# Rstd of the last four groups: one ScalarE root for two of them, a shared pow for the other two

## The diff under test

Groups 12 and 13 now share one pow on GpSimd, and their shift is made on VectorE (`late_shift`). For groups 14 and 15 there is no pow: ScalarE takes the root of var + eps of both groups at once, and VectorE forms rstd = 0.5/std + 0.5 * std/var, a Newton step, from a reciprocal of the root and one of the variance. The blocks of groups 11 to 15 are dealt out anew over the three engines. A Sqrt of one column stands on ScalarE right behind the last gate.

```diff
--- before.py
+++ after.py
@@ -27,15 +27,16 @@
 MASKS = 4
 VALS = 3
 WHOLE_STORES = 12
-PAIRED = 12
+SHIFTS = 12
+ROOTS = 14
 LO_ROW = 32
 STEEP = 1024.0
 
 
-NORM_POOL = {(15, 1): (2,)}
-NORM_ACT = {(11, 0): (0, 1), (11, 1): (2, 3), (12, 0): (0, 1), (12, 1): (2, 3), (13, 0): (0, 1), (13, 1): (2, 3),
-            (15, 1): (3,)}
-NORM_DVE = {(14, 0): (0, 1), (14, 1): (2, 3), (15, 0): (0, 1)}
+NORM_POOL = {(11, 0): (), (11, 1): (3,), (12, 0): (0, 1), (12, 1): (), (13, 0): (0, 1), (13, 1): (2,), (14, 0): (),
+             (14, 1): (2,), (15, 0): (), (15, 1): (2,)}
+NORM_ACT = {(11, 0): (0, 1), (11, 1): (2,), (12, 1): (2, 3), (13, 1): (3,), (14, 1): (3,), (15, 1): (3,)}
+NORM_DVE = {(14, 0): (0, 1), (15, 0): (0, 1)}
 
 
 def gnn_resnorm_kernel(nc, x, adj, w_fwd, w_bwd, w_loop, wg_fwd, wg_bwd, wg_loop,
@@ -78,6 +79,10 @@
         rstd = sb("rstd", [128, GROUPS, GB], F32)
         neg_mean = sb("neg_mean", [128, GROUPS, GB], F32)
         shift = sb("shift", [128, GROUPS, GB], F32)
+        std = sb("std", [128, 2, GB], F32)
+        inverse = sb("inverse", [128, 2, GB], F32)
+        inverse_var = sb("inverse_var", [128, 2, GB], F32)
+        half_ratio = sb("half_ratio", [128, 2, GB], F32)
 
         row_steep = sb("row_steep", [128, GROUPS], F32)
         row_max = sb("row_max", [128, 1], F32)
@@ -146,6 +151,11 @@
         neg_ready = sem("neg_ready")
         rstd_ready = sem("rstd_ready")
         shift_ready = sem("shift_ready")
+
+        std_ready = sem("std_ready")
+        inverse_ready = sem("inverse_ready")
+        inverse_var_ready = sem("inverse_var_ready")
+        half_ratio_ready = sem("half_ratio_ready")
         o_pool = sem("o_pool")
         o_act = sem("o_act")
         o_dve = sem("o_dve")
@@ -190,7 +200,7 @@
             eng.sem_inc(waits_apart, 1)
 
         def norm_pool(g, i):
-            return NORM_POOL.get((g, i), () if g > 10 else (2 * i, 2 * i + 1))
+            return NORM_POOL.get((g, i), (2 * i, 2 * i + 1))
 
         def norm_act(g, i):
             return NORM_ACT.get((g, i), ())
@@ -200,11 +210,10 @@
 
         def unit(g):
 
-
-            return g // 2 + 1 if g < PAIRED else PAIRED // 2 + g - PAIRED + 1
+            return g // 2 + 1
 
         def of_unit(tile, g):
-            return tile[:, g // 2 * 2:g // 2 * 2 + 2, :] if g < PAIRED else tile[:, g:g + 1, :]
+            return tile[:, g // 2 * 2:g // 2 * 2 + 2, :]
 
         def through(of, g, i):
 
@@ -300,7 +309,7 @@
             def make_rstd(g):
                 pool.wait_ge(var_ready, unit(g))
                 pool.tensor_tensor(of_unit(rstd, g), of_unit(var_eps, g),
-                                   minus_half[:, 0:2 if g < PAIRED else 1, :], ALU.pow).then_inc(rstd_ready, 1)
+                                   minus_half[:, :, :], ALU.pow).then_inc(rstd_ready, 1)
 
             def make_shift(g):
                 pool.wait_ge(neg_ready, unit(g))
@@ -309,8 +318,7 @@
                     .then_inc(shift_ready, 1)
 
             def normalise(g, i):
-
-                pool.wait_ge(shift_ready, unit(g) - (g > 14))
+                pool.wait_ge(shift_ready, unit(g))
                 for b in norm_pool(g, i):
                     ts = pool.tensor_scalar(rows[:, g, b, :], rows[:, g, b, :], rstd[:, g, b:b + 1],
                                             shift[:, g, b:b + 1], ALU.mult, ALU.add)
@@ -326,13 +334,12 @@
             make_shift(10)
             normalise(10, 0)
             normalise(10, 1)
+            normalise(11, 1)
             make_rstd(12)
-            make_shift(12)
-            make_rstd(13)
-            make_shift(13)
-            make_rstd(14)
-            make_rstd(15)
-            make_shift(15)
+            normalise(12, 0)
+            normalise(13, 0)
+            normalise(13, 1)
+            normalise(14, 1)
             normalise(15, 1)
 
             pool.wait_ge(general_ready, 1)
@@ -517,8 +524,7 @@
                                accum_out=row_steep[:, g:g + 1]).then_inc(mask_ready, 1)
 
             def normalise(g, i, only=None):
-
-                act.wait_ge(shift_ready, unit(g) - (g > 14))
+                act.wait_ge(shift_ready, unit(g))
                 for b in norm_act(g, i) if only is None else norm_act(g, i)[only:only + 1]:
                     a = act.activation(rows[:, g, b, :], rows[:, g, b, :], ACT.Identity,
                                        bias=shift[:, g, b:b + 1], scale=rstd[:, g, b:b + 1])
@@ -543,11 +549,17 @@
 
             normalise(11, 0, 0)
             make_gate(LAST)
+
+            act.activation(warm[:, :], ident[:, 0:1], ACT.Sqrt)
             normalise(11, 0, 1)
             normalise(11, 1)
-            for g in (12, 13):
-                normalise(g, 0)
-                normalise(g, 1)
+            normalise(12, 1)
+            normalise(13, 1)
+
+            act.wait_ge(stats_ready, GROUPS)
+            act.activation(std[:, :, :], stats[:, ROOTS:, :, 2], ACT.Sqrt, bias=EPS,
+                           scale=1.0 / D).then_inc(std_ready, 1)
+            normalise(14, 1)
             normalise(15, 1)
 
             act.wait_ge(o_pool, through(norm_pool, LAST, 1))
@@ -610,18 +622,44 @@
                 st.then_inc(stats_ready, 1)
 
             def scale_var(g):
-                dve.wait_ge(stats_ready, g // 2 * 2 + 2 if g < PAIRED else g + 1)
+                dve.wait_ge(stats_ready, g // 2 * 2 + 2)
                 dve.tensor_scalar(of_unit(var_eps, g), of_unit(stats[:, :, :, 2], g), 1.0 / D, EPS,
                                   ALU.mult, ALU.add).then_inc(var_ready, 1)
                 dve.tensor_scalar(of_unit(neg_mean, g), of_unit(stats[:, :, :, 1], g), -1.0, 0.0,
                                   ALU.mult, ALU.add).then_inc(neg_ready, 1)
 
             def normalise(g, i):
-                dve.wait_ge(rstd_ready, unit(g))
+
                 for b in norm_dve(g, i):
                     ts = dve.tensor_scalar(rows[:, g, b, :], rows[:, g, b, :], stats[:, g, b, 1:2],
                                            rstd[:, g, b:b + 1], ALU.subtract, ALU.mult)
                 ts.then_inc(o_dve, 1)
+
+            def late_var(g):
+                dve.wait_ge(stats_ready, g + 2)
+                dve.tensor_scalar(of_unit(var_eps, g), of_unit(stats[:, :, :, 2], g), 1.0 / D, EPS,
+                                  ALU.mult, ALU.add).then_inc(var_ready, 1)
+
+            def late_shift(g):
+                dve.wait_ge(rstd_ready, unit(g))
+                dve.scalar_tensor_tensor(out=of_unit(shift, g), in0=of_unit(stats[:, :, :, 1], g), scalar=-1.0,
+                                         in1=of_unit(rstd, g), op0=ALU.mult, op1=ALU.mult).then_inc(shift_ready, 1)
+
+            def invert_var(g):
+                dve.wait_ge(var_ready, unit(g))
+                dve.reciprocal(inverse_var[:, :, :], of_unit(var_eps, g)).then_inc(inverse_var_ready, 1)
+
+            def root_to_rstd(g):
+
+                dve.wait_ge(std_ready, 1)
+                dve.reciprocal(inverse[:, :, :], std[:, :, :]).then_inc(inverse_ready, 1)
+                dve.wait_ge(inverse_var_ready, 1)
+                dve.scalar_tensor_tensor(out=half_ratio[:, :, :], in0=std[:, :, :], scalar=0.5,
+                                         in1=inverse_var[:, :, :], op0=ALU.mult, op1=ALU.mult).then_inc(half_ratio_ready, 1)
+                dve.wait_ge(inverse_ready, 1)
+                dve.wait_ge(half_ratio_ready, 1)
+                dve.scalar_tensor_tensor(out=of_unit(rstd, g), in0=inverse[:, :, :], scalar=0.5,
+                                         in1=half_ratio[:, :, :], op0=ALU.mult, op1=ALU.add).then_inc(rstd_ready, 1)
 
             copy_lo(0)
             copy_lo(1)
@@ -634,21 +672,22 @@
                 copy_lo(g + 2)
                 if g >= 1:
                     measure(g - 1)
-
             make_vals(14)
             make_y(13)
-            scale_var(12)
             measure(13)
             make_vals(15)
+            late_var(12)
             make_y(14)
-            scale_var(13)
             measure(14)
+
             make_y(15)
-            scale_var(14)
+            late_shift(12)
             measure(15)
-            scale_var(15)
+            late_var(ROOTS)
+            invert_var(ROOTS)
+            root_to_rstd(ROOTS)
+            late_shift(ROOTS)
             normalise(14, 0)
-            normalise(14, 1)
             normalise(15, 0)
 
             dve.wait_ge(mask_ready, GROUPS)
```

## The program it belongs to

```python
# x: [64, 128, 128], adj: [64, 128, 128] int
h = x @ W_loop.T
g = h @ Wg_loop.T
vals = (h + b_loop) * sigmoid(g + bg_loop)
out = einsum('bnm,bmd->bnd', swapaxes(adj, -1, -2) == 1, vals)
y = x + relu(out)
m = mean(y, axis=-1); v = var(y, axis=-1)
return (y - m) / sqrt(v + 1e-5)
```

## Baseline

| | |
|---|---|
| time, median of three runs | 60.15 us |
| the profiled execution | 60.14 us, span of its instructions 58.1 us |
| PE (TensorE) busy | 49.8 us, 86% |
| DVE (VectorE) busy | 46.4 us, 80% |
| ACT (ScalarE) busy | 48.4 us, 83% |
| POOL (GpSimd) busy | 36.7 us, 63% |
| pow, 128x4, in the tail | 1.01 us |
| stores in the tail | 8 of 128 KB behind 51.5 us |

### Profiler output for the unedited kernel

One profiled execution on the slowest core, in us unless ns is written; L12 is line 12 of the kernel. 1 busy time (PEld: TensorE's weight loads), 2 busy tenths in 40 slices (PEclk: granted clock), 3 DMA queues, 4 the chain that ended last, 5 costly groups with the idle time before them and its releaser, 6 DMA issues.

```text
span 58.1 us, 1317 instructions
## 1 busy us (share of the span) xinstructions
PE 49.8 (86%) x397; PEld 47.6 (82%) x397; DVE 46.4 (80%) x114; ACT 48.4 (83%) x97; POOL 36.7 (63%) x74
## 2 busy tenths in 40 slices
PE   3999999999999999999999999999999999420100
PEld 3479699999999999999999999999999998510000
DVE  0036409299999998999999899989998999999720
ACT  0833969999999999899999998999999899799400
POOL 6300000000007899989998999999899989889800
PEclk9999999999999999999999999999999999999555
DMA  0569899999999999999999999706601460396594
GB/s 0 140 181 322 236 295 307 292 292 285 295 277 301 287 253 274 255 292 328 317 294 313 330 311 290 217 4 181 180 17 48 133 181 0 102 257 181 167 259 123
DMA packets 25711, 12.80 MB, mean 220 GB/s; under 512 B 868, under 2 KB 25704, under 8 KB 25704
## 3 DMA queue, kind: packets, MB, share of 16 engines
q1 hardware_dynamic: 24760, 12.26, 77.1%
q10 hardware_dynamic: 944, 0.46, 2.8%
HBM read 8.52 MB, written 4.19 MB: 219 GB/s over the span
## 4 chain that ended last, share of the span: by engine, by line
PE 73%; DVE 15%; POOL 4%; issue 2%; ACT 1%; DVEq 0%; POOLq 0%; ACTq 0%
PE hg_ps L383 23%; PE sum_ps L398 18%; PE xT_ps L377 12%; PE hg_ps L388 11%; PE hg_ps L356 4%; POOL rstd L302 4%; DVE vals L597 3%; DVE rows L602 3%; DVE rows L622 3%; DVE stats L608 2%; ACT gate L508 1%; DVE xT_lo L590 1%; DVE var_eps L614 1%; PE xT_ps L412 1%; PE hg_ps L367 1%
## 5 line engine op out<-in xcount | busy, mean ns | idle before, releaser
L302 POOL TENSOR_TENSOR rstd<-var_eps,minus_half 128x8 f32<-128x8 f32 (+1 forms) x10 | 13.8, 1388 | 15.7 <-DVE var_eps L614 15.6
L315 POOL TENSOR_SCALAR rows<-rows,rstd,shift 128x128 f32<-128x128 f32 x45 | 19.6, 453 | 0.7
L398 PE MATMUL sum_ps<-vals,mask 128*128 128x128 f32 x128 | 17.0, 275 | 0.7 <-DVE vals L597 0.7
L383 PE MATMUL hg_ps<-wcat_hi,xT_hi 128*128 128x256 f32 x64 | 17.2, 302 | 0.1
L398 PEld LDWEIGHTS sum_ps<-vals,mask 128*128 128x128 f32 x128 | 15.6, 192 | 0.9 <-issue 0.9
L383 PE MATMUL hg_ps<-wcat_lo,xT_hi 128*128 128x256 f32 x64 | 15.9, 281 | 0.0
L500 ACT ACTIVATE hg_ps<-bias_f 128x1024 f32<-128x1024 f32 x15 | 15.6, 1039 | 0.0
L590 DVE TENSOR_TENSOR xT_lo<-xT_ps,xT_hi 128x512 fp32r<-128x512 f32 x16 | 10.9, 681 | 2.6 <-ACT xT_hi L494 2.6
L597 DVE TENSOR_TENSOR vals<-hg_ps,gate 128x512 f32<-128x512 f32 x16 | 11.1, 691 | 2.3 <-ACT gate L508 2.1
L383 PEld LDWEIGHTS hg_ps<-wcat_hi,xT_hi 128*128 128x128 f32 x64 | 12.1, 189 | 0.5 <-issue 0.5
L383 PEld LDWEIGHTS hg_ps<-wcat_lo,xT_hi 128*128 128x128 f32 x64 | 12.1, 189 | 0.0
(11 more groups left out here) (41 smaller groups left out, 23.6 us busy)
## 6 DMA issues: line engine op xcount, KB each, us to landing
adj_sb<-in_adj SPq DMA_DIRECT2D x16, 256.0 KB, 5.2
rows<-in_x SPq DMA_DIRECT2D x15, 256.0 KB, 5.4
out<-rows SPq DMA_DIRECT2D x12, 256.0 KB, 3.2
out<-rows SPq DMA_DIRECT2D x7, 128.0 KB, 1.9
rows<-in_x ACTq DMA_DIRECT2D x1, 256.0 KB, 3.0
out<-rows ACTq DMA_DIRECT2D x1, 128.0 KB, 2.0
wg_nat<-in_L_gnn_Wg_loop ACTq DMA_DIRECT2D x1, 64.0 KB, 2.2
w_nat<-in_L_gnn_W_loop SPq DMA_DIRECT2D x1, 64.0 KB, 2.1
```

What stands on the lines that cost most here:

```text
L302: pool.tensor_tensor(of_unit(rstd, g), of_unit(var_eps, g), minus_half[:, 0:2 if g < PAIRED else 1, :], ALU.pow).then_inc(rstd_ready, 1)
L315: ts = pool.tensor_scalar(rows[:, g, b, :], rows[:, g, b, :], rstd[:, g, b:b + 1], shift[:, g, b:b + 1], ALU.mult, ALU.add)
L383: pe.matmul(hg_ps[g % 2][:, b, :, :], xT_hi[:, g % 2, b * N:(b + 1) * N], w[:, :, :], start=False, stop=True, skip_group_check=True)
L398: mm = pe.matmul(sum_ps[g % 2][:, b, :], mask[:, g % MASKS, b, :], vals[:, g % VALS, b, :], start=True, stop=True)
```

## Forecast, written ahead of the run

The prediction took the kernel as bound by its tail: rstd, the scaling of groups 12 to 15 and the store queue behind them. Later last issue, 0.4, plus crowded stores, 0.2, made about +0.6 us: 60.7 us, range 60.3 to 61.2.

## On the chip

Slower: a run takes 1.3% more time than it did.

The changed kernel takes 60.97 us, the median of 17 runs (60.37 to 62.6), against 60.13 (59.83 to 60.47) in 17 runs of the kernel before. The ratio is 1.0128, 95% interval 1.0103 to 1.0153: about 0.8 us slower.

The account below looks back on a forecast made before the run.

Parts of the forecast that it names:

- The stores decide: At the kernel's end, the queue of stores outlasts the scaling blocks; SyncE's last issue comes at 55.75 us, where it was 55.34.
- The second half of 13 can leave at 54.4, then issues 0.45 apart: In the store tail, GpSimd's five blocks of 0.44 us from 52.15 free that store; SyncE then issues groups 14 and 15.
- Up to 0.2 for eight stores that press together: Behind 53.1 us, eight stores of 128 KB close together were said to add up to 0.2 us to the time.
- sum of 0.6 us: Forecast loss of the whole kernel: 0.4 us plus 0.2 us for closely packed stores, about 0.6 us slower.
- The root waits behind the blocks of 12 and 13: On ScalarE, three blocks of 0.4 us from 52.15 delay the root to 53.4, though its statistics lay ready at 52.8.
- 0.65 for the VectorE steps: After the root for groups 14 and 15, VectorE's small dependent operations take 0.65 us, giving their shift at 54.35 us.
- The table load falls into an idle stretch: On ScalarE, the one added table load was claimed to fall where the engine has nothing to do.
- The way to the other side: Strongest counter-case in the tail: root does not wait, queue drains faster, scaling ends by 54.9, time 59.8 us; faster 0.07.

## Afterwards

### Why the prediction was right, and which of its steps were off

The prediction was 60.7 us (60.3 to 61.2) with slower at 0.80; the kernel took 60.97 us against 60.13, ratio 1.0128. Direction and main mechanism were right. Four steps were off: the distance of the last issues, the added term of 0.2 us, the time of the VectorE steps and the place of the table load. The sizes of the sum partly made up for each other, so that it came as near as it did is in part luck.

**The main cause.** The change makes the rstd of groups 12 and 13 later: one shared pow of 1.64 us has to wait for the statistics of 13, and the shift is then made on VectorE behind the last residual add. Their scaling starts 1.5 us later, counted from the last product (2.86 against 1.38 us), and the first of the last eight 128 KB stores leaves 1.56 us later (3.84 against 2.28). SyncE then issues these stores one right behind the other, 0.43 to 0.59 us apart, but only 0.68 us of it is made up: SyncE's last issue is 0.88 us later (6.93 against 6.05), and the span ends 2.76 us behind it as before (2.77). With 12 and 13 scaled early, by another group's rstd, the kernel took 59.94 us where the kernel before took 59.97 on the same chip (ratio 0.9991), so the whole loss was gone. That kernel also had the rstd of 14 and 15 0.65 us earlier, since ScalarE no longer had blocks of 12 and 13 in front of the root; the late groups 12 and 13 cost by both ways. With the shared pow and its dealing of blocks alone undone and the root kept, it took 60.12 us (ratio 1.0050): of the 0.77 us that the change's ratio stands for, 0.47 go with the shared pow and 0.30 stay. In the trace the 0.30 hang on the dealing too: the second half of 13 leaves 0.25 later than before the change, held by GpSimd's blocks, and the first store of 14 follows it without waiting for the root chain.

**The stores decide: right.** The prediction said that the engines' blocks end earlier than the queue is empty. With the root chain taken out, so that the blocks of 14 and 15 were ready early, the kernel took 60.91 us: nothing gained. With half the bytes in the last eight stores it took 59.83 us, about 1.0 us less (ratio 0.9963).

**The second half of 13 can leave at 54.4, then issues 0.45 apart: the first part right, the second the term that was mis-sized.** GpSimd's five blocks took 2.18 us and ended 5.11 us after the last product; 54.4 had stood for 5.12. But SyncE was at work on the issue before until 54.97: the store left 0.25 later, and the three issues behind it took 1.57 us, not 1.35. Together these are the 0.47 by which SyncE's last issue came later than forecast (0.88 us, where 0.41 had been said). In the kernel before, the first four stores stood 0.77 apart, held by their blocks, and the last three gaps were 0.41, 0.52 and 0.53, already more than 0.45 in the mean. With all of them back to back they stand 0.43 to 0.59 apart, 0.51 on average (3.09 us for six gaps).

**Up to 0.2 for eight stores that press together, as a later landing: wrong place.** The last landing did not move: SyncE's last store lands 2.3 us behind its issue in both kernels, and the span ends 2.76 against 2.77 us behind it. What closer stores cost shows in the gaps between the issues. So the sum of 0.6 us came near 0.8 with one term too small and one that wasn't there.

**The root waits behind the blocks of 12 and 13: right.** The last statistics end at 53.26, ScalarE makes the root at 53.74, once its three blocks are through, 4.03 us after the last product where 4.1 had been forecast.

**0.65 for the VectorE steps: too small.** From the end of the root at 53.94 to the end of the shift at 55.03 they took 1.09 us. Each waits for the one before it, and the two Newton products took 0.31 and 0.33 us, not the 0.17 of a small operation. (The sum behind it has a slip as well: from 54.35 on, four blocks of 0.27 end at 55.43 and not at 55.35; nothing hung on it.) The size mattered little, since the queue was as late: without any root chain SyncE's last issue came 0.01 us earlier. It is not free everywhere. With 12 and 13 early, 0.27 us more in this chain made SyncE's stores of 14 and 15 0.27 later, and the kernel rose from 59.94 to 60.23 us (ratios 0.9991 and 1.0054, on two chips). In the changed kernel both limits lie within 0.1 us of each other: the blocks for the first store of 14 are ready at about 55.55, the queue comes to it at 55.57.

**The table load falls into an idle stretch: wrong.** In the kernel before, ScalarE was scaling group 11 there (three blocks from 49.07 on, 1.25 us). The load of 1.28 us and the Sqrt of one column stand in front of group 11's last blocks, and its 256 KB store leaves at 51.98 instead of 50.4, 2.27 instead of 1.12 us after the last product. In the changed kernel that store held nothing up: its data had moved by 53.9 us, and the DMA engines were idle until 54.4, when the data of the first store of 12 began to move. With the pows of 12 and 13 as before, the load is part of the reason why the first store of 12 left at 2.98 and not 2.28; what it costs by itself no run shows. The Trainium skill ("ScalarE: Activation LUTs", "What ACT_TABLE_LOAD costs") gives about 1283 ns for the load and another 1380 ns of drain for each switch of set. The trace agrees with the first (1.28 us) and not with the second: the gate ended at 49.61, the load began at 49.63, and the activation behind it at 50.92.

**The way to the other side** needed the root not to wait and the queue to drain faster than its issues stood apart before. In the changed kernel the second happened, as the issues stood 0.51 us apart on average where it had been 0.63, but the root did wait and the queue began too late. In the kernel with 12 and 13 early the root did not wait, and the time was 59.94 us, near the 59.8 given for that case.

What stays open: the shared pow can't be told from its dealing of blocks, as the run that undid it gave ScalarE the first blocks of 12 again; the interval of that run (0.9990 to 1.0109) leaves the split of 0.47 and 0.30 loose; and no run had 12 and 13 early with the rstd of 14 and 15 as late as in the changed kernel, which would show how much of the gain came by each way.

### What to carry to other kernels

When the last results leave through one queue, look for the first store of the tail and not for the last computation: work that is made later but all at once leaves at the pace at which the queue issues it, here 0.51 us for each store of 128 KB, and it gives back only part of the delay. Cutting the chain of the very last groups was worth nothing here while that queue was as late, and taking one of two limits away shows only the other, so both have to be taken away once, and each alone. Before a table load or any helper is put into a gap of an engine, read from the timeline what that engine releases next behind it.

### What the hardware did that was not expected

- The span ended 2.66 to 2.83 us behind SyncE's last issue in all seven kernels with stores of 128 KB, and 2.05 us behind it with 64 KB. The Trainium skill ("DMA: Bandwidth & Descriptors", "Issuing engines are not separate DMA queues") says that DMAs from different engines run on the same 16 DMA engines and interleave. By that rule ScalarE's last store takes its part of the same drain as SyncE's, and the trace agrees: ScalarE issues at 56.25, among SyncE's at 56.15 and 56.64, and its store and SyncE's last one land 2.3 us later, where SyncE's others take 1.9 to 2.0.
- GpSimd's block of 128x128 took 0.44 us (five in 2.18), but two took 1.08 while VectorE was scaling blocks too. The Trainium skill ("GPSIMD Engine Reference", "Specifications") says that GpSimd's access to SBUF is shared with VectorE, with contention for VectorE instructions in a 2-port mode or with two SBUF inputs; these rows agree with such a contention, though no row says in which mode VectorE's blocks ran. Which of the two engines pays differs: with the root chain taken out GpSimd's blocks mostly stood 0.43 us apart beside VectorE's, and it was VectorE's four that took 1.51 us instead of 1.11.
- An issue of a 128 KB store took SyncE 0.37 us by itself and 0.44 to 0.49 right behind another. It doesn't take busy DMA engines for that: in the changed kernel the issue of 53.98 took 0.46 us while the DMA engines moved nothing, from 53.9 to 54.4.
- The same two Newton products of 128x8 took 0.31 and 0.33 us in the changed kernel, and 0.17 each in the kernel with 12 and 13 early, in which GpSimd was idle at the time. GpSimd at work is not enough to explain it: with own pows for 12 and 13 it was scaling blocks as well, and they took 0.16 and 0.17. The cause is open.
- With the granted clock at 1.00 in that stretch of both runs (full speed, 2.4 GHz), the first projections took 0.35 to 0.47 us each in one profiled run and 0.28 to 0.36 in another, which moved everything behind them by some 0.45 us. What made them longer isn't shown. A difference of this size between two kernels is better read from a point close to the change.
